# Norm statistics computed at the end of the layer before, in an eight-layer fp32 kernel

## The chip, the cores and the metric

One core of one Trainium2 chip. The metric is device time of one execution, in microseconds (us); the figure of a kernel is the median of its runs. All of x, 4 batches of 512 tokens with 128 features, stays in on-chip memory from the first load to the store.

## What is computed

Eight layers in a row, each on the normalised x and added to it; only the norm and the order of the layers matter here:

```python
def _layernorm(x, axis=-1, eps=1e-05):
    m = jnp.mean(x, axis=axis, keepdims=True)
    v = jnp.var(x, axis=axis, keepdims=True)
    return (x - m) / jnp.sqrt(v + eps)
...
    x = L0_attn_a_x                                  # (4, 512, 128)
    x = x + _L0_attn_a_ref(_layernorm(x, axis=-1), ...)   # la: attention, 16 heads, bias from a small network
    x = x + _L0_ffn_ref(_layernorm(x, axis=-1), ...)      # lb: 8 experts that choose tokens
    x = x + _L0_attn_b_ref(_layernorm(x, axis=-1), ...)   # lc: linear attention, with a norm of its own inside
    x = x + _L0_ffn_ref(_layernorm(x, axis=-1), ...)      # ld: as lb
    x = x + _L1_attn_a_ref(_layernorm(x, axis=-1), ...)   # le: selective scan, normalises once more, adds its normed input
    x = x + _L1_ffn_ref(_layernorm(x, axis=-1), ...)      # lf: 32 experts, six to a token
    x = x + _L1_attn_b_ref(_layernorm(x, axis=-1), ...)   # lg: delta rule in chunks
    x = x + _L1_ffn_ref(_layernorm(x, axis=-1), ...)      # lh: as lf
    return x
```

## The kernel before

x lies in `k.x` as 128 partitions (a token each) by 16 tiles by 128 features; four tiles are a batch. A first block loads x with one DMA of 1024 KB and makes constants on GpSimd (POOL). Then each of the eight layers is a block of its own, with a program for each engine: SP issues loads and stores, PE is TensorE, DVE VectorE, ACT ScalarE. A block ends in a barrier of all engines, so a layer's weight loads are issued by SP behind the barrier. A last block stores x with one DMA. Their tags are la to lh, as in the listing above, and lead the names of their tiles.

Each layer begins with the same steps, the class `Norm`. `statistics` (L149 to L154): DVE runs bn_stats on 16 tiles, bn_aggr on 16 tiles, and adds eps to the variances; a `link` between the groups makes DVE wait for its own last write. `scalar_sqrt` (L158): ACT takes the root, for which it loads its table of that function first. `normalise` (L168, L170): DVE takes the reciprocal and writes the 16 tiles of `xn`. `tensor` (L181): PE transposes them batch by batch into four banks as soon as four tiles are there. `scalar_copy` (L188): ACT copies each bank to `xnT`. In le these steps are written out (L1354 to L1367), with a second variance and its root for the norm of the normed x; ACT's L1270 spreads an identity, and L1275 takes the place of the copies and needs the gains from the last load of the layer.

What follows in each head: in lb and ld L877, the logits of the gate, from all of `xnT`; in lc L1091, which also waits for all seven loads; in lf and lh L1897, the logits, and then the first products with the experts' weights (L1885 to L1887); in lg PE begins with L2257, which waits for all loads, and transposes `xn` only then. In la DVE has, between the statistics and `normalise`, a short chain for the bias: L477 to L481 (magnitude and sign of the distances), ACT's logarithm ahead of L481, and ACT's Relu (L430) behind it; POOL meanwhile clears `la_stack` (L361).

`idle_products` (L48) are bf16 products on the identity into a bank that nobody reads. PE does 16 of them at the start of lb and ld and 14 at the start of lf and lh, and others later in lb, ld, le and lg.

The end of each layer adds its result to x. la (L564), le (L1439) and lg (L2252): DVE adds a bank of 128x512 per batch as PE completes it. lb and ld: a loop over the eight experts, four passes with two experts each, and in each expert 16 scalar_tensor_tensor on a tile (L860). lc: its inner norm (statistics, L1075, L1077), times gamma (L1079), added to x (L1080), each over all 16 tiles. lf and lh: one add per batch (L1849, `add_acc`), three of them inside the loop over the units of experts, the last at the end.

## Time and profile before

| what | value |
| --- | --- |
| runs of the kernel before | 1674.36, 1665.25, 1674.33 us |
| their median | 1674.33 us |
| span of the profiled execution | 1670.0 us |
| PE busy | 1398.8 us, 84% of the span |
| DVE busy | 1165.6 us, 70% |
| ACT busy | 772.4 us, 46% |
| POOL busy | 731.1 us, 44% |

The profile holds one execution. Its span runs from its first instruction to the end of its last; it has no run time of its own beside that, so the span stands 4.3 us under the median of the three runs. A busy share is a mean over eight layers with different limits; to judge a seam between two layers one needs the timeline there. In rows of the timeline the numbers are the start, the busy time, the engine and line, what is written from what, how many, and in brackets the engine's idle time ahead of it and what ended it. SPq is SP's queue: the moment of a DMA's issue.

### The profile page before, as it was taken

The page shows a single profiled execution, that of the slowest core. Times are in us where ns is not written, and L with a number is a line of the kernel's source. Part 1 is how long each engine was busy: PE and PEld are TensorE (multiplying, and loading weights), DVE is VectorE, ACT ScalarE, POOL GpSimd, SP SyncE. Part 2 cuts the span into 40 slices and gives each one's busy share as a digit, 9 for nine tenths or more (in the row PEclk, how much of TensorE's full clock was granted, in tenths as well). Part 3 has the DMA queues.
Part 4 walks back from the last instruction along what each step waited for, and adds up shares of the span by engine and source line. Part 5 has one row for each costly group of instructions (what it writes and reads, how often), then busy time and mean ns, then how long its engine had stood idle before and what let it go on. Part 6 is the DMA issues. An engine that isn't in the chain of part 4 may idle for free. (4 is left out here: it accounts for less than half of the span.)

```text
span 1670.0 us, 26904 instructions
## 1 busy us (share of the span) xinstructions
PE 1398.8 (84%) x9143; PEld 946.9 (57%) x9143; DVE 1165.6 (70%) x2854; ACT 772.4 (46%) x1410; POOL 731.1 (44%) x921
## 2 busy tenths in 40 slices
PE   4799999956996539997799899889997777599998
PEld 3333323234885326884477677667884377376886
DVE  5877777556556675557889799778775754769776
ACT  2277767740222221225877575445554411064654
POOL 3833423024652026630088788046674051006665
PEclk9599999987998859998899999899997899789999
DMA  1244240000010000101011111544540000164554
GB/s 42 63 104 144 78 140 24 2 26 12 27 38 12 1 25 14 38 26 19 23 39 41 37 40 31 200 119 125 133 133 14 0 1 1 23 219 123 138 131 107
DMA packets 77883, 104.77 MB, mean 63 GB/s; under 512 B 25184, under 2 KB 43120, under 8 KB 77232
## 3 DMA queue, kind: packets, MB, share of 16 engines
q1 hardware_dynamic: 77760, 103.23, 21.6%
q8 instruction: 65, 1.06, 0.3%
q14 instruction: 58, 0.48, 0.1%
HBM read 92.81 MB, written 10.39 MB: 62 GB/s over the span
## 5 line engine op out<-in xcount | busy, mean ns | idle before, releaser
L526 DVE CUSTOM_DVE_ANT_1 la_neg<-bank,la_table 128x512 f32<-128x512 f32 x256 | 166.4, 688 | 45.2 <-PE bank L617 44.6
L1699 POOL TENSOR_TENSOR lh_h_low<-lh_hidden,lh_h_high 128x512 fp32r<-128x512 f32 x84 | 111.2, 1325 | 153.9 <-ACT lh_h_high L1732 153.7
L1412 DVE TENSOR_TENSOR_SCAN le_h<-le_keep,bank 128x512 f32<-128x512 f32 x128 | 152.2, 1209 | 25.7 <-issue 21.3
L1497 PEld LDWEIGHTS bank<-le_diag,le_dtxT 128*128 128x128 f32 x1024 | 125.6, 191 | 57.9 <-issue 41.7
L1699 POOL TENSOR_TENSOR lf_h_low<-lf_hidden,lf_h_high 128x512 fp32r<-128x512 f32 x84 | 111.2, 1325 | 106.1 <-ACT lf_h_high L1732 105.1
L1497 PE MATMUL bank<-le_diag,le_dtxT 128*128 128x128 f32 x1024 | 132.4, 277 | 21.2 <-DVE le_h L1412 13.6
L453 ACT ACTIVATE la_probT<-bank 128x512 f32<-128x512 f32 x256 | 135.7, 606 | 13.7 <-PE bank L636 11.6
L1722 ACT ACTIVATE bank<-bank 128x512 f32<-128x512 f32 x144 | 83.7, 581 | 60.5 <-PE bank L1887 58.8
L48 PE MATMUL bank<-ident 128*128 128x512 bf16 x168 | 52.2, 480 | 63.2 <-DVEq L830 40.5
L1255 POOL TENSOR_TENSOR le_hc<-le_h,le_c_row 128x512 f32<-128x512 f32 x64 | 81.3, 1270 | 31.8 <-issue 22.3
L1345 ACT ACTIVATE le_keep<-le_dt,le_A 128x512 f32<-128x512 f32 x128 | 87.1, 711 | 17.5 <-DVE le_h L1412 17.5
L1258 POOL TENSOR_TENSOR le_hc<-le_hc 128x512 f32<-128x512 f32 x64 | 81.2, 1269 | 7.2 <-DVE le_hc L1420 2.3
L1324 ACT ACTIVATE le_diag<-ident,le_bT 128x128 f32<-128x128 f32 x192 | 60.9, 389 | 46.1 <-PE bank L1497 46.1
L636 PE MATMUL bank<-la_bias_parts,la_spread 96*32 96x512 bf16 x1024 | 81.1, 394 | 0.0
L1732 ACT ACTIVATE lf_h_high<-lf_hidden 128x512 fp32r<-128x512 f32 x84 | 52.8, 629 | 46.8 <-DVE lf_hidden L1870 46.1
L1732 ACT ACTIVATE lh_h_high<-lh_hidden 128x512 fp32r<-128x512 f32 x84 | 52.8, 629 | 46.8 <-DVE lh_hidden L1870 46.0
L1862 DVE SCALAR_TENSOR_TENSOR xn<-bank,lh_weight 128x512 f32<-128x512 f32 x72 | 49.7, 690 | 34.5 <-ACT bank L1722 23.0
L1862 DVE SCALAR_TENSOR_TENSOR xn<-bank,lf_weight 128x512 f32<-128x512 f32 x72 | 49.7, 690 | 34.2 <-ACT bank L1722 23.0
L617 PE MATMUL bank<-la_qkT 48*128 48x512 bf16 x256 | 66.9, 412 | 7.5 <-DVE la_nmax L526 7.2
L48 PEld LDWEIGHTS bank<-ident 128*128 128x128 bf16 x168 | 19.1, 119 | 94.0 <-issue 42.1
L647 PE MATMUL bank<-la_probT,la_v 128*32 128x512 f32 x512 | 67.4, 601 | 3.7 <-ACT la_mixT L466 3.5
L417 POOL COPY la_v<-xn 128x128 f32<-128x128 f32 x16 | 4.7, 293 | 149.6 <-PE bank L647 149.6
(578 smaller groups left out, 3687.6 us busy)
## 6 DMA issues: line engine op xcount, KB each, us to landing
lf_weight<-lf_scratch SPq DMA_DIRECT2D x128, 128.0 KB, 3.0
lh_weight<-lh_scratch SPq DMA_DIRECT2D x128, 128.0 KB, 3.1
le_c_row<-le_scratch SPq DMA_DIRECT2D x32, 256.0 KB, 3.1
la_table<-la_scratch SPq DMA_DIRECT2D x4, 1792.0 KB, 7.1
lf_weight<-lf_scratch SPq DMA_DIRECT2D x64, 64.0 KB, 2.2
lh_weight<-lh_scratch SPq DMA_DIRECT2D x64, 64.0 KB, 2.2
la_bias_parts<-la_scratch_parts SPq DMA_DIRECT2D x12, 248.0 KB, 6.1
lb_w1s<-in_L_ffn_w_dram SPq DMA_DIRECT2D x8, 256.0 KB, 2.8
```

The lines of the kernel that those rows point to most:

```text
L453: act.activation(probT[:, u % NPT, :], k.bank[RING1 + u % RING2][:], ACT.Exp).then_inc(exped, 1)
L526: dve.tensor_tensor_reduce(out=neg[:, u % 2, :].rearrange("p (c i) -> p c i", i=P), in0=k.bank[u % RING1][:].rearrange("p (c i) -> p c i", ...
L636: last = pe.matmul(k.bank[RING1 + u % RING2][i * CG:(i + 1) * CG, :], spread[:], bias_parts[:, n // B % 2, 2 * hp + e, w:w + T], start=Fal ...
L1255: pool.tensor_tensor(hc[:, p % PAIRS, 1, :], h[:, (2 * p + 1) % UN, :], c_row[:, blk % ROWS, :], ALU.mult).then_inc(pool_weighed, 1)
L1258: pool.tensor_tensor(hc[:, p % PAIRS, 0, :], hc[:, p % PAIRS, 0, :], hc[:, p % PAIRS, 1, :], ALU.add).then_inc(paired, 1)
L1345: act.activation(keep[:, q % UN, :], dt_[:, c, g * G2 + bb, :], ACT.Exp, scale=A[:, c, n:n + 1]).then_inc(keep_ready, 1)
L1412: dve.tensor_tensor_scan(h[:, i, :], keep[:, i, :], k.bank[4 + q % 2][:], 0.0, ALU.mult, ALU.add).then_inc(scanned, 1)
L1497: last = pe.matmul(k.bank[4 + q % 2][:, j * P:(j + 1) * P], dtxT[:, (g * G2 + bb) * TPB + j, c, :], diag[:, d % DIAGS, j, :], start=True, ...
L1699: pool.tensor_tensor(h_low[:, u % RING, :], hidden[:, u % RING, :], h_high[:, u % RING, :].bitcast(F32), ALU.subtract)\
L1722: act.activation(k.bank[v % GB][:], k.bank[v % GB][:], ACT.Silu).then_inc(silu_ready, 1)
L1732: act.activation(h_high[:, u % RING, :], hidden[:, u % RING, :], ACT.Copy).then_inc(h_high_ready, 1)
L1862: dve.scalar_tensor_tensor(gated[:, n % 2, :], sl, 1.0 if t < ET else ALPHA, weight[:, n % WR, :], ALU.mult, ALU.mult)\
```

## The change

The statistics of a layer's norm are computed at the end of the layer before it. `Core` now owns `stats`, `mv`, `vare`, `std` and `rstd` (each of the last three with two rows, the second for le). After a batch's add, each layer calls `batch_statistics` (four bn_stats, four bn_aggr, with links); after the last batch `variances` (two operations), ACT's `roots` on both rows at once, `inverse_roots` (a reciprocal on both rows, and `moved`, minus the mean times the inverse root, for the last four tiles). ACT loads its root table with `load_sqrt` in la, lc, le and lf between other work near the end, and in lb and ld behind the loop. In the new layer DVE normalises 12 tiles, and ACT, with `scalar_last`, the four of the last batch. The idle products at the start of lb, ld, lf and lh are taken out. In lb and ld the last two experts are taken out of the loop so that the last one can carry the statistics; in lc the inner norm's last steps go batch by batch. x is loaded in four parts, and the first block does la's statistics. lh stores each chunk of x in its loop, or at its end for the last, and the last block is gone.

```diff
+    def batch_statistics(self, dve, link, b):
+        for t in range(b * TPB, (b + 1) * TPB):
+            last = dve.bn_stats(self.stats[:, t, :], self.x[:, t, :])
+        link(last)
+        for t in range(b * TPB, (b + 1) * TPB):
+            last = dve.bn_aggr(self.mv[:, t, :], self.stats[:, t, :])
+        link(last)
+    def variances(self, dve, var_ready):
+        dve.tensor_scalar(self.vare[:, 1, :], self.mv[:, :, 1], 1.0 + LN_EPS, LN_EPS * LN_EPS, ALU.mult, ALU.add)
+        dve.tensor_scalar(self.vare[:, 0, :], self.mv[:, :, 1], LN_EPS, None, ALU.add).then_inc(var_ready, 1)
+    def load_sqrt(self, act):
+        act.activation(self.table[:], self.eps[:], ACT.Sqrt)
+    def roots(self, act, var_ready, std_ready):
+        act.wait_ge(var_ready, 1)
+        act.activation(self.std[:], self.vare[:], ACT.Sqrt).then_inc(std_ready, 1)
+    def inverse_roots(self, dve, std_ready):
+        dve.wait_ge(std_ready, 1)
+        dve.reciprocal(self.rstd[:], self.std[:]).then_inc(std_ready, 1)
+        dve.wait_ge(std_ready, 2)
+        dve.scalar_tensor_tensor(self.moved[:], bcast(self.mv[:, NT - TPB:NT, 0], (0, 2), (2, TPB)), -1.0, self.rstd[:, :, NT - TPB:NT], ALU.mult, ALU.mult)
...
 class Norm:
+    def scalar_last(self, act, dst=None, i=0):
         k = self.k
+        dst = k.xn if dst is None else dst
+        for j in range(TPB):
+            t = NT - TPB + j
+            act.activation(dst[:, t, :], k.x[:, t, :], ACT.Identity, bias=k.moved[:, i, j:j + 1], scale=k.rstd[:, i, t:t + 1]).then_inc(self.last_ready, 1)
+    def vector(self, dve):
         k = self.k
-        dve.wait_ge(self.std_ready, 1)
-        link(dve.reciprocal(self.rstd[:], self.std[:]))
-        for j in range(NT):
+        for t in range(NT - TPB):
...
     def tensor(self, pe, src=None, ready=None):
         for g in range(B):
-            pe.wait_ge(ready, 4 * (g + 1))
+            if g < B - 1:
+                pe.wait_ge(ready, 4 * (g + 1))
+            else:
+                pe.wait_ge(self.last_ready, TPB)
...
 @@ la, DVE; le and lg alike @@
                 dve.tensor_tensor(xb, xb, k.bank[4 + g][:], ALU.add).then_inc(added, 1)
+                dve.wait_ge(added, g + 1)
+                k.batch_statistics(dve, link, g)
+            k.variances(dve, norm.var_ready)
+            k.inverse_roots(dve, norm.std_ready)
...
 @@ lb and ld, PE's start and DVE's loop @@
-            k.idle_products(pe, 16, 7)
             norm.tensor(pe)
...
-            with dve.Fori(0, E // 2) as i:
+            with dve.Fori(0, E // 2 - 1) as i:
+                expert(i, 0, False)
+                expert(i, 1, False)
+            expert(E // 2 - 1, 0, False)
+            expert(E // 2 - 1, 1, True)
...
 @@ lc, DVE @@
-            link(dve.tensor_tensor(r[:], r[:], bcast(gam[:, 0:1], (0, NT), (1, D)), ALU.mult))
-            dve.tensor_tensor(k.x[:], k.x[:], r[:], ALU.add)
+            for b in range(B):
+                for t in range(b * TPB, (b + 1) * TPB):
+                    last = dve.tensor_scalar(r[:, t, :], r[:, t, :], mv2[:, t, 0:1], rstd2[:, t:t + 1], ALU.subtract, ALU.mult)
+                link(last)
+                tiles = slice(b * TPB, (b + 1) * TPB)
+                link(dve.tensor_tensor(r[:, tiles, :], r[:, tiles, :], bcast(gam[:, 0:1], (0, TPB), (1, D)), ALU.mult))
+                link(dve.tensor_tensor(k.x[:, tiles, :], k.x[:, tiles, :], r[:, tiles, :], ALU.add))
+                k.batch_statistics(dve, link, b)
...
 @@ le, ACT's start @@
-            act.activation(both_std[:], both[:], ACT.Sqrt).then_inc(norm.std_ready, 1)
+            norm.scalar_last(act, z2, 1)
...
 @@ lf and lh: SP's loop, add_acc, PE's start @@
+                if out is not None and c and s == LAG + 4 + WR:
+                    store_x(c - 1)
...
                 dve.tensor_tensor(xc, xc, k.bank[7][:], ALU.add).then_inc(acc_used, 1)
+                if out is None:
+                    dve.wait_ge(acc_used, c + 1)
+                    k.batch_statistics(dve, link, c)
...
-            k.idle_products(pe, 14, 4)
             norm.tensor(pe)
...
 @@ the first block @@
-                sp.dma_start(k.x[:], a["L0_attn_a_x"].rearrange("b (j p) d -> p (b j) d", p=P)).then_inc(x_loaded, 16)
-                sp.wait_ge(x_loaded, 16)
+                for b in range(B):
+                    sp.dma_start(k.x[:, b * TPB:(b + 1) * TPB, :], a["L0_attn_a_x"][b].rearrange("(j p) d -> p j d", p=P)).then_inc(x_loaded[b], 16)
+            @block.vector
+            def _(dve):
+                link = Link(dve, counted)
+                for b in range(B):
+                    dve.wait_ge(x_loaded[b], 16)
+                    k.batch_statistics(dve, link, b)
+                k.variances(dve, var_ready)
+                k.inverse_roots(dve, std_ready)
```

DVE at the end of lb and the start of lc, in the kernel before; the branches stand where one block ends and the next begins:

```order
L854 COPY lb_y<-bank 128x512
L860 SCALAR_TENSOR_TENSOR x<-bank,lb_gate,x 128x128 x16
L863 REGISTER_ALU
L846 REGISTER_ALU
L846 COMPARE_AND_BRANCH
L695 UNCONDITIONAL_BRANCH
L1040 UNCONDITIONAL_BRANCH
L149 BN_STATS lc_stats<-x 128x6 x16
L152 BN_AGGR lc_mv<-lc_stats 128x2 x16
L154 TENSOR_SCALAR lc_vare<-lc_mv 128x16
L168 RECIPROCAL lc_rstd<-lc_std 128x16
L170 TENSOR_SCALAR xn<-x,lc_mv,lc_rstd 128x128 x16
```

The same place in the changed kernel, from the last batch's adds on (the three batches ahead of it look alike):

```order
L890 SCALAR_TENSOR_TENSOR x<-bank,lb_gate,x 128x128 x4
L60 BN_STATS stats<-x 128x6 x4
L63 BN_AGGR mv<-stats 128x2 x4
L68 TENSOR_SCALAR vare<-mv 128x16
L69 TENSOR_SCALAR vare<-mv 128x16
L81 RECIPROCAL rstd<-std 128x32
L83 SCALAR_TENSOR_TENSOR moved<-mv,rstd 128x8
L721 UNCONDITIONAL_BRANCH
L1089 UNCONDITIONAL_BRANCH
L188 TENSOR_SCALAR xn<-x,mv,rstd 128x128 x12
```

The bn_stats and bn_aggr stood behind the branch and now stand ahead of it, four and four behind each batch's adds; the reciprocal goes with them, and four of the 16 `xn` tiles have left DVE.

ACT at the end of ld and the start of le, before:

```order
L695 UNCONDITIONAL_BRANCH
L1263 UNCONDITIONAL_BRANCH
L1267 ACT_TABLE_LOAD
L1267 ACTIVATE le_both_std<-le_both 128x32
L1270 ACTIVATE le_spread<-ident 32x2048 x3
L1275 ACTIVATE xnT<-bank,le_lngb 128x512 x4
```

and in the changed kernel, where `table` and `std` are the tiles that `Core` owns:

```order
L73 ACT_TABLE_LOAD
L73 ACTIVATE table<-eps 128x1
L77 ACTIVATE std<-vare 128x32
L721 UNCONDITIONAL_BRANCH
L1320 UNCONDITIONAL_BRANCH
L183 ACTIVATE le_z<-x,moved,rstd 128x128 x4
L1326 ACTIVATE le_spread<-ident 32x2048 x3
L1331 ACTIVATE xnT<-bank,le_lngb 128x512 x4
```

The table load and the root are ahead of the branch now, and the four tiles of `le_z` stand ahead of the spread.

PE from the end of la to the gate's logits of lb, before:

```order
L214 UNCONDITIONAL_BRANCH
L865 UNCONDITIONAL_BRANCH
L48 MATMUL bank<-ident 128x512 x16
L181 MATMUL bank<-ident,xn 128x128 x16
L870 MATMUL bank<-ident,lb_gw 128x8
L877 MATMUL bank<-lb_gwT,xnT 128x8 x16
```

and in the changed kernel, with its own line numbers:

```order
L235 UNCONDITIONAL_BRANCH
L906 UNCONDITIONAL_BRANCH
L202 MATMUL bank<-ident,xn 128x128 x16
L910 MATMUL bank<-ident,lb_gw 128x8
L917 MATMUL bank<-lb_gwT,xnT 128x8 x16
```

The 16 idle products between the branch and the transposes are gone, and nothing has taken their place.

## Rows read from the trace of the kernel before

**Rows 1.** Timeline across the barrier from lb to lc: start, length, engine, line
```profile
516.97 4.23 DVE L860 SCALAR_TENSOR_TENSOR x<-bank,lb_gate,x 128x128 f32<-128x128 f32 x16 [1.32 <-PE bank L949]
...
521.64 0.34 SPq L1012 DMA_DIRECT2D lc_wqv<-in_L_attn_b_Wq_dram  x1
...
521.68 3.19 DVE L149 BATCH_NORM_STATS2 lc_stats<-x 128x6 f32<-128x128 f32 x16 [0.49 <-PEq L695]
...
524.91 1.17 DVE L152 BATCH_NORM_AGGREGATE lc_mv<-lc_stats 128x2 f32<-128x6 f32 x16
...
525.85 0.43 SPq L1014 DMA_DIRECT2D lc_bet<-in_L_attn_b_beta_dram  x1
...
526.11 0.17 DVE L154 TENSOR_SCALAR lc_vare<-lc_mv 128x16 f32<-128x16 f32 x1
...
526.86 4.19 DVE L170 TENSOR_SCALAR xn<-x,lc_mv,lc_rstd 128x128 f32<-128x128 f32 x16
...
531.80 1.41 PEld L1091 LDWEIGHTS bank<-lc_wqv,xnT 128*128 128x128 f32 x4
```

**Rows 2.** DMA issues of two short windows, lc and le: KB each, us to landing
```profile
lc_bet<-in_L_attn_b_beta_dram SPq DMA_DIRECT2D x1, 64.0 KB, 3.5
...
le_lngb<-in_L_attn_a_ln_b_dram SPq DMA_DIRECT2D x1, 0.5 KB, 2.4
```

**Rows 3.** Timeline of the head of le
```profile
760.51 0.34 SPq L1211 DMA_DIRECT2D le_win<-in_L_attn_a_w_in_dram  x1
...
766.49 0.43 SPq L1221 DMA_DIRECT2D le_lngb<-in_L_attn_a_ln_b_dram  x1
...
771.18 2.12 ACT L1275 ACTIVATE xnT<-bank,le_lngb 128x512 f32<-128x512 f32 x3
```

**Rows 4.** Timeline of the start and the end of lg
```profile
1274.20 0.47 PE L2257 MATMUL bank<-ident,lg_w 128*128 128x128 f32 x1 [9.02 <-DMA lg_gc<-in_L_attn_b_g_dram]
...
1450.01 0.69 DVE L2252 TENSOR_TENSOR x<-x,bank 128x512 f32<-128x512 f32 x1 [0.19 <-PE bank L2392]
```

**Rows 5.** One line's instructions, ACT's Identity with two pointers: ns min, median, max
```profile
L1342 ACT ACTIVATE x<-x,le_shift,le_grow x16: 477/478/484, 832.5 to 860.2; 128x128 f32<-128x128 f32 x16
```

**Rows 6.** The page's DMA issues: KB each, median us to landing
```profile
lb_w1s<-in_L_ffn_w_dram SPq DMA_DIRECT2D x8, 256.0 KB, 2.8
```

**Rows 7.** Timeline of the first block and the head of la
```profile
0.86 0.90 SPq L2405 DMA_DIRECT2D x<-in_L_attn_a_x_dram  x1
...
7.21 1.28 ACT L158 ACT_TABLE_LOAD   x1 [7.21 <-PEq L2402]
...
9.00 5.22 POOL L361 MEMSET la_stack<- 128x6144 bf16 x1
...
11.68 2.57 DVE L154 TENSOR_SCALAR la_vare<-la_mv 128x16 f32<-128x16 f32 x1
...
18.84 1.24 ACT L430 ACTIVATE la_probT<-la_probT,la_b1c,la_w1c 32x1024 f32<-32x1024 f32 x1 [1.36 <-DVE la_probT L481]
```

**Rows 8.** Timeline of the seams la to lb and lc to ld, in parts
```profile
347.35 0.69 DVE L564 TENSOR_TENSOR x<-x,bank 128x512 f32<-128x512 f32 x1 [0.20 <-PE bank L679]
...
360.23 4.26 PE L877 MATMUL bank<-lb_gwT,xnT 128*128 128x8 f32 x32 [0.58 <-ACT xnT L188]
...
583.65 2.29 DVE L1080 TENSOR_TENSOR x<-x,lc_r 128x2048 f32<-128x2048 f32 x1
...
597.66 6.01 PE L877 MATMUL bank<-ld_gwT,xnT 128*128 128x8 f32 x32 [0.62 <-ACT xnT L188]
```

**Rows 9.** Timeline across the barrier from le to lf
```profile
1055.71 0.69 DVE L1439 TENSOR_TENSOR x<-x,bank 128x512 f32<-128x512 f32 x1 [1.10 <-PE bank L1541]
...
1066.65 4.05 PE L1897 MATMUL bank<-lf_gwT,xnT 128*128 128x32 f32 x32
```

**Rows 10.** Timeline of the end of the program
```profile
1664.47 0.41 SPq L2438 DMA_DIRECT2D out_dram<-x  x1
```

**Rows 11.** Busy time by engine, granted clock, DMA share, GB/s, early in lf
```profile
1070.50:1073.00 2.50, 2.50 (x7) 2.02 (x8) 1.43 (x7) 1.88 (x2) 0.00 (x0) 0.50 1.02 415
```

More of the change, by code:

```diff
@@ L33, in __init__ @@
         self.eps = self.sb("eps", [P, 1])
+        self.stats = self.sb("stats", [P, NT, 6])
+        self.mv = self.sb("mv", [P, NT, 2])
+        self.vare = self.sb("vare", [P, 2, NT])
+        self.std = self.sb("std", [P, 2, NT])
+        self.rstd = self.sb("rstd", [P, 2, NT])
+        self.table = self.sb("table", [P, 1])
+        self.moved = self.sb("moved", [P, 2, TPB])
         self.token_weights = None
@@ L473, in _ @@
             link = Link(dve, order)
-            norm.statistics(dve, link, k.x)
             dve.wait_ge(rel_ready, 1)
@@ new lines, in expert @@
+            def expert(i, s, statistics):
+                e = i * 2 + s
+                dve.tensor_copy(gate[:], gates[:, bass.ds(e, 1), :].rearrange("p e j -> p (e j)")).then_inc(gate_ready, 1)
+                for n in range(B):
+                    dve.wait_ge(turned, e * B + n + 1)
+                    dve.tensor_copy(place[:, n, :], k.bank[3 + n % 2][:].bitcast(BF16)[:, 0:T]).then_inc(place_ready, 1)
+                dve.wait_ge(y_done, e + 2)
+                dve.tensor_copy(y[:], k.bank[5][:].rearrange("p (n d) -> p n d", d=D)).then_inc(y_ready, 1)
+                dve.wait_ge(gate_ready, e + 1)
+                for n in range(B):
+                    dve.wait_ge(out_ready, e * B + n + 1)
+                    for j in range(TPB):
+                        t = n * TPB + j
+                        last = dve.scalar_tensor_tensor(k.x[:, t, :], k.bank[OUT_BANKS[n]][:, j * D:(j + 1) * D], gate[:, t:t + 1],
+                                                        k.x[:, t, :], ALU.mult, ALU.add)
+                    last.then_inc(out_added, 1)
+                    if statistics:
+                        dve.wait_ge(out_added, e * B + B + n + 1)
+                        k.batch_statistics(dve, link, n)
+                dve.wait_ge(out_added, e * B + B + B)
@@ L1155, in sem @@
             return k.sem(f"{tag}_{name}")
[L1157 to L1160 removed]
+        norm = Norm(k, tag)
         grow = sb("grow", [P, NT])
@@ L1348, in _ @@
                     build(d)
+            k.load_sqrt(act)
+            k.roots(act, norm.var_ready, norm.std_ready)
         @block.vector
@@ L1439, in _ @@
                 dve.tensor_tensor(xv, xv, k.bank[4 + g % 4][:], ALU.add).then_inc(added, 1)
+                dve.wait_ge(added, g + 1)
+                k.batch_statistics(dve, link, g)
+            k.variances(dve, norm.var_ready)
+            k.inverse_roots(dve, norm.std_ready)
         @block.tensor
@@ L1690, in _ @@
                     sp.dma_start(weight[i * P // rows:(i + 1) * P // rows, n % WR, :], row).then_inc(loaded_weight[n % WR], 16)
+            if out is not None:
+                store_x(B - 1)
+                sp.wait_ge(x_stored, 16 * B)
         @block.gpsimd
@@ L1752, in _ @@
             round_hidden(U - 1)
+            if out is None:
+                k.load_sqrt(act)
             copy_acc(B - 1)
+            if out is None:
+                k.roots(act, norm.var_ready, norm.std_ready)
         @block.vector
@@ L1878, in _ @@
             add_acc(B - 1)
+            if out is None:
+                k.variances(dve, norm.var_ready)
+                k.inverse_roots(dve, norm.std_ready)
         @block.tensor
@@ L2251, in _ @@
                 xv = k.x[:, b * TPB:(b + 1) * TPB, :].rearrange("p j d -> p (j d)")
-                dve.tensor_tensor(xv, xv, k.bank[b][:], ALU.add)
+                link(dve.tensor_tensor(xv, xv, k.bank[b][:], ALU.add))
+                k.batch_statistics(dve, link, b)
+            k.variances(dve, norm.var_ready)
+            k.inverse_roots(dve, norm.std_ready)
         @block.tensor
```

163 lines of the change are left out of this document (70 added, 93 removed).

## The prediction

> **What bounds the kernel now.** I read the page first: no engine fills the span, and the eight layers stand one behind the other, each closed by a barrier of all engines. The change touches only the seams between them, so I went to the timeline around every barrier, to see in each which engine finishes last before it and what the first long piece of PE work behind it waits for. The moment at which SP issues the first load of a layer stands for the barrier; where no row shows it, it lies some 0.3 us behind DVE's last instruction.
>
> The seam from lb to lc is the pattern [rows 1]. DVE adds the last expert until 521.20; the barrier is at 521.64; 16 bn_stats (3.19) and 16 bn_aggr (1.17) follow; from the start of the variance to the start of xn another 0.75 us go by (variance, ACT's root, reciprocal); then 16 xn tiles of 4.19. So DVE alone carries the first 9.4 us of a layer, and ends the layer ahead of it as well. That is the point on which everything turns: statistics moved from behind a barrier to ahead of it stay on DVE's path, unless DVE had gaps there or something else ran late behind the barrier.
>
> The second limit is the loads, which SP issues only after the barrier. In lc the last of seven goes out at 525.85 [rows 1] and lands 3.5 us later [rows 2], at 529.35, which is barrier + 7.7; PE's L1091 waits for all seven, yet its first weight load starts at 531.80 [rows 1], so they have 2.45 us to spare. In le the last load is issued at 766.49 [rows 3] and takes 2.4 [rows 2]: barrier + 8.4, against L1275's start at + 10.67 [rows 3]. In lg PE already waits for the loads, its 9.02 us of idle time up to 1274.20 [rows 4]. A head that gets shorter can gain only down to these marks.
>
> **The change part by part.** Three prices are used at every seam. *Statistics of a batch:* four bn_stats at 3.19/16 plus the first one's fill, 0.86; four bn_aggr in the same way, 0.35; two links of 0.03 and one behind: 1.30 us [rows 1]. *The end chain:* two variances, ACT's root over 128x32, a reciprocal over 128x32, and `moved`: the 0.75 of today [rows 1], 0.1 more for the second variance, 0.1 for the wider reciprocal and some 0.2 for `moved`: 1.15 us. *The head:* DVE starts xn some 0.1 us after the barrier (a little more in the experts' layers) instead of 5.2, and does 12 tiles, 12/16 of 4.19 = 3.15; ACT's four tiles, at 478 ns each [rows 5], take 1.9 beside them. At a bare seam (four batches ahead, head shortened by 5.2 plus 1.05) this is 5.2 + 1.15 against 6.25: next to nothing gained or lost. Only gaps and late partners make a difference, seam by seam:
>
> - *Start, +1.4 (−2.1 to +3.5).* A 256 KB load lands in 2.8 us [rows 6], so the first part of x is there at about 4.1; DVE then runs 4 x 1.27 + 1.15 to 10.3, and the barrier moves from 7.21 to 10.7: +3.5. In the layer DVE no longer has statistics ahead of L478, but POOL clears la_stack from barrier + 1.8 to + 7.0, and L154, 0.17 us elsewhere [rows 1], took 2.57 and ended with that memset [rows 7]. I expect L478 to be held in the same way: L478, L479 and L481, at today's durations, then end at + 9.4, and the Relu behind them, today at 18.84 [rows 7] or barrier + 11.6, starts at + 9.5: 2.1 come back. Were L478 not held, 5.6 would; were nothing gained, +3.5 would stay. The Trainium skill, "SBUF — State Buffer", section "SBUF: two separate sides", says that a DVE instruction in a two-port mode and a GpSimd instruction exclude each other, the first holding the ports to its end. By that rule L478 waits for the memset and the seam costs +1.4; without it the seam gains 2.1. The one trace row that bears on it, L154, agrees.
> - *la to lb, +1.0 (+0.3 to +1.9).* Ahead of la's last add DVE idled only 0.20 us [rows 8]: adds at 0.89 apart, 3.36 in all, become 4 x 1.99 (0.69 and 1.30) + 1.15, and the barrier comes 5.8 later. In lb, L877 ended at 364.49 [rows 8], barrier + 16.2. Now the last xnT copy is at about + 6, and L877 takes 4.3 to 6.0: 11.35 in the middle, 4.8 back.
> - *lb to lc, +4.0 (+2.7 to +4.0).* DVE is the last engine in lb, and the last expert's 16 adds (4.23) are full: barrier + 6.4. In lc, xnT would be ready near + 5.7, but L1091 then waits for the loads at + 7.75, where its weight load started at + 10.15 before: 2.4 back. The lower end has lc's loads land 1.3 us sooner.
> - *lc to ld, +1.4 (+0.7 to +2.5).* The same tail, and the norm inside lc is split: two 128x2048 operations of 2.29 (L1080 is the second [rows 8]) become eight of 0.69, +0.95, with more links: barrier + 7.6. Back: L877's end at 603.67 [rows 8], barrier + 17.5, comes to about + 11.35, 6.15.
> - *ld to le, +4.1 (+3.2 to +4.1).* Barrier + 6.4. In le, ACT's own work ahead of L1275 (four tiles, then the spread) is done a microsecond before the loads are complete at + 8.4 [rows 2, 3]: L1275 gains 2.3 and not 6.25.
> - *le to lf, 0.0 (−1.2 to +4.4).* Here the tail has gaps: DVE idles 1.10 us ahead of the last add [rows 9] and as much ahead of the others, so four times 1.99 against a spacing of 1.79, and the end chain in place of nothing, add only 3.2 in all (1.30 for the last batch, 1.15, and some 0.2 in each of three gaps). L1897 ended at 1070.70 [rows 9], barrier + 14.0, and now ends near + 10.3 (xnT by + 6.2, its own 4.05): 3.7 back, −0.5. Inside lf's loop three batches of statistics run on DVE in the units that also turn the accumulator; DVE is nearly full in these, idle in the next ones: +0.5, between nothing and 3 x 1.27 = 3.8.
> - *lf to lg, +2.5.* Only the last batch is left at the end: 1.30 + 1.15 = 2.45. Nothing comes back, as lg's first PE instruction waits for loads issued after the barrier [rows 4].
> - *lg to lh, +0.7 (0 to +1.8).* From the first add at 1450.01 [rows 4] DVE is full: 4 x 1.99 + 1.15 ends at 1459.15 instead of 1454.42, +4.7; L1897 gives back 4.0, as in lf.
> - *End, −2.8 (−3.5 to −2.0).* One 1024 KB store after a barrier, issued at 1664.47 with the span ending at 1670.0 [rows 10], becomes a 256 KB store behind the last add: 2.8 [rows 6] instead of 5.5, and no barrier ahead of it, less what the issue itself takes. The three earlier stores lie in SP's queue among the weight loads of lh, which run ahead of their use.
>
> ACT's table loads (1.28 each [rows 7]) move to the tails, where ACT waits for PE ahead of its last copies: nothing; without that cover each would cost its 1.28. Sum: 1.4 + 1.0 + 4.0 + 1.4 + 4.1 + 0.0 + 2.5 + 0.7 − 2.8 = **+12.3 us**, with ends +2.6 and +22.7. The profiled execution has a span of 1670.0, 4.3 under the median of the runs, 1674.33; I take the sum to hold for both: 1674.33 + 12.3 = **1686.6 us**.
>
> **The rivals.** *Hidden statistics (faster):* if the tails had room for them, each of the seven seams would lose 6.2 us of head and pay only the last batch, 2.4, and the start and end 2.1 and 2.8: −31, so 1643. For it: le's gaps [rows 9] and lf's loop. Against: in five of the seven tails DVE is the engine that ends, and three heads meet the loads. *Colder TensorE (slower by over 1%):* the change takes away the 16 or 14 idle products at the start of the four expert layers. In ld L877 took 6.01 us, though the products stood ahead of it, in lb 4.26 [rows 8]. If without them all four heads run at the lower level, 1.2 GHz, as lf's early products do today for 2.5 us (granted clock 0.50 [rows 11]), lb and ld give back about a microsecond less each and lf and lh as much, 4 in all, their early products cost 1 to 2 more each, and lf's loop pays the full 3.8: 12.3 + 4 + 3 + 3.3 = +23, so 1697. It decides once two of these three come true. Against: the granted clock had fallen behind the products already today. *No difference:* lc's and le's loads land sooner (2.2 by the lower ends above), L478 is not held (3.5), and the four expert heads and lf's loop come out at their lower ends (0.7 + 0.7 + 1.2 + 0.7): 12.3 − 9.0 = +3.3, so 1678. For it: each price at a head is a middle between a warm and a cold PE. Against: three things have to fall on the same side. The change does what it says in any of these: statistics are outside the heads by the order of the instructions.
>
> **How the numbers follow.** The forecast as worked out has 0.55, no difference 0.19, the colder engine 0.18, hidden statistics 0.08. About 1%, 16.7 us, is what a measurement of this kernel can tell from no change: faster by more than that are the hidden statistics alone, 0.08; slower by more is the colder engine and the forecast's upper edge, 0.20; within 1% is the rest, 0.72. The range leaves out the hidden statistics and the worst of the colder engine: from 1668 (the lower end of the sum and run-to-run differences below) to 1697.
>
> **What would show it.** In the profile of the changed kernel: bn_stats ahead of every barrier, and DVE the last engine in la, lb, lc, ld and lg with the barrier 5 to 7 us later in each layer's own time; L1091 of lc and L1275 of le waiting for a DMA at barrier + 7.7 and + 8.4; lg's first PE instruction still at + 8; L477 to L479 of la ending with POOL's memset; the last store some 2.8 us. I am wrong if a tail hides more than its gaps (barriers under 4 us later), if the loads land much sooner, or if L877 and the loops of lf and lh run slower than before.

## The result and the profile after

The changed kernel takes 1691.87 us (median of 4 runs, 1688.96 to 1694.98), the kernel before on the same chip 1669.79 (1664.86 to 1674.36): ratio 1.0129 [1.0098, 1.0161], 21.5 us slower by that ratio. The two profiled executions have spans of 1689.4 and 1670.0, 19.4 apart, and mean granted clocks of 0.908 and 0.924. The forecast was +12.3.

The seams look as foreseen. This is the timeline across the barrier from lb to lc, as in [rows 1]:

```profile
521.20 1.13 DVE L890 SCALAR_TENSOR_TENSOR x<-bank,lb_gate,x 128x128 f32<-128x128 f32 x4 [1.32 <-PE bank L989]
522.36 0.87 DVE L60 BATCH_NORM_STATS2 stats<-x 128x6 f32<-128x128 f32 x4
523.27 0.38 DVE L63 BATCH_NORM_AGGREGATE mv<-stats 128x2 f32<-128x6 f32 x4
...
531.12 0.17 DVE L68 TENSOR_SCALAR vare<-mv 128x16 f32<-128x16 f32 x1
...
531.41 0.23 ACT L77 ACTIVATE std<-vare 128x32 f32<-128x32 f32 x1 [14.63 <-DVE vare L69]
...
532.48 0.34 SPq L1057 DMA_DIRECT2D lc_wqv<-in_L_attn_b_Wq_dram  x1
532.51 1.65 ACT L183 ACTIVATE xn<-x,moved,rstd 128x128 f32<-128x128 f32 x4 [0.88 <-PEq L721]
532.53 3.16 DVE L188 TENSOR_SCALAR xn<-x,mv,rstd 128x128 f32<-128x128 f32 x12 [0.30 <-PEq L721]
...
535.23 0.43 SPq L1059 DMA_DIRECT2D lc_bet<-in_L_attn_b_beta_dram  x1
...
538.87 0.73 PEld L1151 LDWEIGHTS bank<-lc_wqv,xnT 128*128 128x128 f32 x4 [1.56 <-DMA lc_bet<-in_L_attn_b_beta_dram]
```

A batch of statistics takes 0.87 and 0.38 and a few hundredths of links, the chain from L68 to the barrier 1.36, and the head begins with `xn` at once. From the start of the last expert's adds to the barrier it is 11.28 us, against 4.67 in [rows 1]. ACT's root waited 14.63 us for DVE: its table load lay under that wait. L1151 waits 1.56 us for the last load, which was issued at barrier + 2.75 and not at + 4.21 as in [rows 1]: the issue of the third load held SP for 1.88 us before, 0.42 now. In the view of DMA issues it lands after:

```profile
lc_bet<-in_L_attn_b_beta_dram SPq DMA_DIRECT2D x1, 64.0 KB, 3.6
```

So L1151 starts at barrier + 6.4, where + 7.75 was foreseen. In le and lg the loads are the limit too, against [rows 3, 4] (the last two rows are the first add of lg's tail and the first load behind it):

```profile
774.55 0.34 SPq L1268 DMA_DIRECT2D le_win<-in_L_attn_a_w_in_dram  x1
...
782.96 1.45 ACT L1331 ACTIVATE xnT<-bank,le_lngb 128x512 f32<-128x512 f32 x2 [1.07 <-DMA le_lngb<-in_L_attn_a_ln_b_dram]
...
1285.08 0.43 SPq L2130 DMA_DIRECT2D lg_wo<-in_L_attn_b_Wo_dram  x1
...
1290.12 0.47 PE L2332 MATMUL bank<-ident,lg_w 128*128 128x128 f32 x1 [10.31 <-DMA lg_gc<-in_L_attn_b_g_dram]
...
1466.81 0.69 DVE L2324 TENSOR_TENSOR x<-x,bank 128x512 f32<-128x512 f32 x1 [0.20 <-PE bank L2467]
...
1476.33 0.31 SPq L1709 DMA_DIRECT2D lh_gw<-n_L_ffn_gate_weight_dram  x1
```

In the kernel before, the issue of the same load of lg took longer, and those behind it went out later:

```profile
1268.01 1.30 SPq L2059 DMA_DIRECT2D lg_wo<-in_L_attn_b_Wo_dram  x1
```

The head of la, which answers to [rows 7]:

```profile
10.63 0.35 SPq L338 DMA_DIRECT2D la_w1c<-in_L_attn_a_w_rpe_dram  x1
...
12.20 1.11 POOL L380 TENSOR_SCALAR_AFFINE_SELECT la_turn<-la_turn 128x128 f32<-128x128 f32 x1
...
13.26 5.75 POOL L382 MEMSET la_stack<- 128x6144 bf16 x1
...
13.88 5.67 DVE L501 TENSOR_SCALAR la_mixT<-la_mixT 32x1024 f32<-32x1024 f32 x1
...
20.83 1.24 ACT L452 ACTIVATE la_probT<-la_probT,la_b1c,la_w1c 32x1024 f32<-32x1024 f32 x1 [5.55 <-DVE la_probT L503]
22.12 0.13 PEld L596 LDWEIGHTS bank<-la_probT,la_w 32*16 32x16 f32 x2 [22.12 <-ACT la_probT L452]
```

One instruction of 0.69 us (the same one in the kernel before) lasts 5.67 and ends half a microsecond behind POOL's memset. And the head of lf, which answers to [rows 9]:

```profile
1070.56 0.34 SPq L1709 DMA_DIRECT2D lf_gw<-n_L_ffn_gate_weight_dram  x1
...
1072.25 0.31 PE L1962 MATMUL bank<-ident,lf_gw 32*128 32x32 f32 x1 [6.49 <-DMA lf_gw<-n_L_ffn_gate_weight_dram]
...
1072.49 3.67 PE L202 MATMUL bank<-ident,xn 128*128 128x128 f32 x16
...
1075.96 6.88 PE L1968 MATMUL bank<-lf_gwT,xnT 128*128 128x32 f32 x32
...
1082.64 0.77 PE L1957 MATMUL bank<-lf_x_high,lf_wu_high 128*128 128x512 f32 x1
```

L1968 takes 6.88 us where the same line took 4.05 [rows 9]. The windows by stage (busy time and count of PE, PEld, DVE, ACT and POOL, then granted clock, DMA share, GB/s) say why: 0.50 is the lower level, 1.2 GHz, and it holds from the transposes through L1968 into the first products:

```profile
1071.00:1076.00 5.00, 3.75 (x18) 3.69 (x19) 3.73 (x13) 3.80 (x10) 0.00 (x0) 0.50 0.70 167
1076.00:1083.00 7.00, 7.00 (x34) 7.00 (x34) 1.81 (x3) 3.08 (x6) 0.00 (x0) 0.50 0.95 358
1083.00:1090.00 7.00, 7.00 (x22) 5.49 (x22) 5.64 (x36) 4.62 (x8) 0.00 (x0) 0.68 1.04 426
```

The kernel before, in the stretch that holds its transposes' end and the same line of logits:

```profile
1063.00:1071.00 8.00, 6.89 (x51) 6.09 (x50) 5.59 (x17) 5.71 (x10) 0.00 (x0) 0.92 0.98 396
```

The clock falls a second time, at the first turn of lf's accumulator, where PE waits 2.5 us for ACT in both kernels. The first row is from the changed kernel, the second the same product in the kernel before:

```profile
1159.43 0.77 PE L2015 MATMUL bank<-lf_h_high,lf_wd_high 128*128 128x512 f32 x1 [2.49 <-ACT xn L1798]
...
1146.33 0.47 PE L1944 MATMUL bank<-lf_h_high,lf_wd_high 128*128 128x512 f32 x1 [2.50 <-ACT xn L1736]
```

The granted clock is 0.50 from 1159.4 to 1162.0 in the changed kernel and 1.00 from 1146.3 to 1148.0 in the one before. In lh it is the same: this product takes 0.77 behind a wait of 2.50 in the changed kernel, and 0.47 behind 2.51 before.

The end of the program, against [rows 10]:

```profile
1685.94 0.69 DVE L1915 TENSOR_TENSOR x<-x,bank 128x512 f32<-128x512 f32 x1 [4.77 <-PE bank L2028]
1686.65 0.40 SPq L1726 DMA_DIRECT2D out_dram<-x  x1
```

From the last add's start to the end of the span it is now 3.4 us. All of it as a ledger of the two profiled executions, in us, after less before, with the prediction's own parts in brackets. A tail ends with the barrier behind the layer (the start counts as one), a head with the first long piece of PE's work (ACT's L1331 in le), a middle is what lies between:

| layer | head | middle | tail |
| --- | --- | --- | --- |
| start | | | +3.4 [+3.5] |
| la | −1.4 [−2.1] | +1.5 [0] | +5.95 [+5.8] |
| lb | −5.0 [−4.8] | −0.2 [0] | +6.6 [+6.4] |
| lc | −4.0 [−2.4] | −0.6 [0] | +7.9 [+7.6] |
| ld | −6.3 [−6.15] | −0.4 [0] | +6.6 [+6.4] |
| le | −2.3 [−2.3] | −1.15 [0] | +3.3 [+3.2] |
| lf | −1.75 [−3.7] | +2.5 [+0.5] | +2.4 [+2.45] |
| lg | −1.15 [0] | +0.9 [0] | +4.9 [+4.7] |
| lh | −2.1 [−4.0] | +2.9 [0] | −3.0 [−2.8] |
| sum | −24.0 [−25.45] | +5.4 [+0.5] | +38.0 [+37.25] |

### The profile page after: what moved, and what is told of

Same layout as the page of the kernel before. It is cut to its first block and busy times, and to the rows that moved or that the text cites. A ratio compares the mean times of both kernels' runs of the same rounds, so it can differ in the third digit from the quotient of the medians.

```text
span 1689.4 us, 26797 instructions
## 1 busy us (share of the span) xinstructions
PE 1391.8 (82%) x9083; PEld 950.6 (56%) x9083; DVE 1169.0 (69%) x2843; ACT 787.0 (47%) x1449; POOL 731.6 (43%) x921
## 5 line engine op out<-in xcount | busy, mean ns | idle before, releaser
L55 PE MATMUL bank<-ident 128*128 128x512 bf16 x108 | 34.6, 491 | 47.4 <-DVEq L859 40.5
L801 POOL TENSOR_SCALAR lb_pick<-lb_number,lb_own 128x128 bf16<-128x128 f32 x120 | 69.7, 603 | 0.8
```

## The experiments

The tails are settled by the ledger. Open was what kept the heads from giving back more, and the 7 us by which the prediction fell short. Theory C: TensorE's lower level in the heads, where the products on the identity are gone. Theory P: POOL's memset in la. Theory W: the waits for loads in lc, le and lg. Rivals stand with each run. Ratios are to the kernel before, on the same chip. "Logits" below is the line that is L1968 after and L1897 before, in the order lf, lh.

**The products taken out of the kernel before** (e1).

```diff
-            k.idle_products(pe, 16, 7)
             norm.tensor(pe)
...
-            k.idle_products(pe, 14, 4)
             norm.tensor(pe)
```

> The kernel before, without the idle products at the start of lb, ld, lf and lh and with nothing else changed. Theory C (the changed kernel lost some 7 us because TensorE runs at its lower level in the heads of lf and lh once these products are gone): L1897 takes about 6.9 us instead of 4.0 in both layers and the first products behind it go 0.43 apart instead of 0.23 for some time, 3 to 5 us for each of the two layers; lb's L877 may take 6.0 instead of 4.3, ld's is at 6.0 already: 7 to 12 us slower in all. Rival R (TensorE falls to the lower level there in any case, since it idles in the longer tails; the products do nothing): within 2 us of before.

Measured: 1.0012 [0.9984, 1.0040]. Logits 3.8 and 6.9 us; the gate's line in lb and ld 7.0 and 7.0, against 4.26 and 6.01 [rows 8]. Three of the four lines are colder, lf's is not, and the expected 7 to 12 us are not there: C falls in the form that these products alone hold the clock up.

**Products at the ends of the layers of the changed kernel** (e2): behind the last products of la, lc, le and lg PE keeps working while DVE does the last statistics; in lc it starts them once DVE is through with batch 1 (`warm`).

```diff
+            k.idle_products(pe, 24, 0)
...
+            pe.wait_ge(warm, 1)
+            k.idle_products(pe, 16, 0)
...
+            k.idle_products(pe, 20, 0)
...
+            k.idle_products(pe, 14, 7)
```

> The changed kernel with idle products on TensorE at the end of la, lc, le and lg, ahead of the barrier, where it idles while DVE does the statistics (24, 16, 20 and 14 of them). Theory C: L1968 takes 4 to 5 us instead of 6.9 in lf and lh and the first products go 0.23 apart sooner; 6 to 8 us faster than the changed kernel, so some 14 us slower than before. Rival R: no difference to the changed kernel, 21 us slower than before, or one or two more where a count of products outlasts the tail.

Measured: 1.0080 [1.0049, 1.0111], 8 us under the changed kernel by the ratios, with intervals that overlap, while the span is 0.9 us longer than the changed kernel's; logits 6.9 and 6.9, lf 212.6 and lh 213.0 us from barrier to barrier, as in the changed kernel (212.7, 213.0). The timeline of PE and the windows, end of le and head of lf:

```profile
1066.62 4.48 PE L55 MATMUL bank<-ident 128*128 128x512 bf16 x20
1073.28 0.24 PE L1969 MATMUL bank<-ident,lf_gw 32*128 32x32 f32 x1 [2.18 <-DMA lf_gw<-n_L_ffn_gate_weight_dram]
...
1076.63 6.87 PE L1975 MATMUL bank<-lf_gwT,xnT 128*128 128x32 f32 x32
```

```profile
1066.60:1071.00 4.40, 4.40 (x22) 1.86 (x20) 3.90 (x21) 0.23 (x1) 0.00 (x0) 1.00 0.00 0
1073.30:1076.60 3.30, 2.98 (x17) 2.70 (x18) 2.56 (x8) 2.65 (x7) 0.00 (x0) 0.73 0.91 236
1076.60:1083.40 6.80, 6.80 (x35) 6.80 (x33) 1.72 (x3) 2.85 (x5) 0.00 (x0) 0.50 0.90 324
```

The clock is at its upper level up to the barrier and falls in the head, behind 2.18 us without work and the transposes with their gaps. So C does not hold either in the form that products ahead of the barrier are enough.

**The store by chunk alone, in the kernel before** (e3): `layer_moe_tokens` takes `out`, and SP stores a chunk of x as soon as it is added.

```diff
+            def store_x(c):
+                sp.wait_ge(acc_used, c + 1)
+                sp.dma_start(out[c].rearrange("(j p) d -> p j d", p=P), k.x[:, c * TPB:(c + 1) * TPB, :]).then_inc(x_stored, 16)
...
-                sp.dma_start(out.rearrange("b (j p) d -> p (b j) d", p=P), k.x[:]).then_inc(stored, 16)
```

> The kernel before with only the store of lh changed: each chunk of x is stored in the loop, the last at the end, and the last block is gone. By the sum of the prediction: 2.8 us faster, between 2.0 and 3.5; the last store lands 2.8 us after its issue. Rival: the three earlier stores hold up weight loads of lh in SP's queue, and 1 to 2 us are lost in the loop: 0 to 1.5 us faster.

Measured: 0.9951 [0.9920, 0.9983], 8 us faster, between 3 and 13. The term of −2.8 lies just beyond the near end. From the last add's start to the end of the span it is 3.43 us here, as in the changed kernel, against 6.45: −3.0 in the profile, as in the ledger. The code ahead of lh is that of the kernel before, and yet its logits take 4.0 and 6.9 here.

**la's stack cleared in the first block** (e4): POOL's memset runs beside the load of x, into a tile that is kept for la.

```diff
-        stack = sb("stack", [P, NSLOT, 2, TPB, GH, PARTS, HD], BF16)
+        stack = k.la_stack
...
-            link(pool.memset(stack[:], 0.0))
...
+                link(pool.memset(k.la_stack[:], 0.0))
```

> The changed kernel with la_stack cleared by POOL in the first block instead of at the start of la. Theory P (DVE's L501 is held by POOL's memset, 5.67 us for 0.7): L501 takes 0.7 us, the Relu starts some 6 us behind the barrier instead of 10.2, and la's head gets 4 us shorter: 3 to 4.3 us faster than the changed kernel, 17 to 18 slower than before. Rival: the memset holds the statistics of the first block in the same way, or the head of la is bound by something else by 2 us less: 0 to 1.5 us faster.

Measured: 1.0043 [1.0019, 1.0067]. The timeline of the first block and the head of la:

```profile
2.03 5.22 POOL L2509 MEMSET la_stack<- 128x6144 bf16 x1
...
10.46 0.35 SPq L338 DMA_DIRECT2D la_w1c<-in_L_attn_a_w_rpe_dram  x1
...
13.72 1.40 DVE L498 TENSOR_SCALAR la_mixT<-la_mixT 32x1024 f32<-32x1024 f32 x1
...
17.75 0.12 PEld L593 LDWEIGHTS bank<-la_probT,la_w 32*16 32x16 f32 x2 [17.75 <-ACT la_probT L449]
```

The instruction that took 5.67 us takes 1.40, and PE starts at barrier + 7.3 where it was + 11.5. P is shown, at 4.4 us on the span. By the ratios the changed kernel and this one are 14 us apart; the rest of la is shorter too, by 5.8, at a mean granted clock of 0.95 against 0.93, and this edit does not explain that. Logits 6.9 and 6.9.

**The loads of lc, le and lg issued in la** (e5), behind SP's own work there, into tiles that are kept for them.

```diff
+            k.load_early(sp, ('lc', 'le', 'lg'))
...
-            for i, w in enumerate((Wq, Wk, Wv)):
-                sp.dma_start(w3[:, i, :], w).then_inc(loaded_w, 16)
...
+            sp.wait_ge(loaded_w, 16 * NW)
```

> The changed kernel with the loads of lc, le and lg issued by SP at the end of its work in la, hundreds of microseconds ahead, into tiles that stay reserved until their layer ends. Theory W (these three heads end with loads issued behind the barrier): in lg, PE starts right behind the barrier instead of 8.9 us later and its projections come 5 us sooner; in le, L1331 starts at barrier + 7.4 (ACT's own work) instead of 8.4; in lc the loads now land near barrier + 6, so 0.5 at most. 6 us faster than the changed kernel (5 to 7), the layers lb, lf and lh unchanged. Rival: the heads are bound by DVE, ACT and PE just behind the loads; 0 to 2 us faster.

Measured: 1.0040 [1.0018, 1.0062], 15 us under the changed kernel by the ratios. lg takes 187.3 us instead of 193.1, lc 66.9 instead of 67.9, le 295.8 instead of 296.0. PE in the head of lg, whose barrier is at 1273.9:

```profile
1273.93 0.45 PE L2359 MATMUL bank<-ident,lg_w 128*128 128x128 f32 x1 [3.49 <-PEq L1654]
...
1277.54 3.41 PE L249 MATMUL bank<-ident,xn 128*128 128x128 f32 x16
```

PE starts with the barrier and not 6.9 us behind it. W is shown for lg (−5.8). In lc PE starts at barrier + 5.0 instead of + 6.4, but the layer's −1.0 is no more than it differs by where the loads are left alone (67.9 to 70.4 in the changed kernel, e4 and e7). In le the line L1331 starts at barrier + 7.4 instead of + 8.4, as expected, and the layer is as long as before. lf is 4.9 shorter in this execution, with logits at 4.1, from no edit near it; lh's are at 6.9.

**Both, e4 and e5 together** (e6).

> The changed kernel with la_stack cleared in the first block and with the early loads together. Theories P and W: the gains add, 4.4 us in la's head and 6 in lc, le and lg, 10 us and the part of la that changes from run to run: between 3 us faster and 6 us slower than before. Rival (the statistics ahead of the barriers cost more than the ledger says): 10 or more slower than before.

Measured: 1.0003 [0.9982, 1.0023], as the kernel before. Logits 4.1 and 6.9.

**The products put back at the starts of the four heads** (e7).

```diff
+            k.idle_products(pe, 16, 7)
             norm.tensor(pe)
...
+            k.idle_products(pe, 14, 4)
             norm.tensor(pe)
```

> The changed kernel with the idle products put back at the start of lb, ld, lf and lh: one part of the change undone. Theory C (the products keep TensorE at its upper level in the heads): L1968 takes 4 to 4.5 us instead of 6.9 in lf and lh and the first products behind it go 0.23 apart at once; but the products themselves now lie on the path, 3.2 to 6 us from barrier + 1.7 while xn is ready at + 1.2, so the whole stays within 3 us of the changed kernel. Theory R (the level there depends on when the granted clock last changed, not on these products): L1968 is at 6.9 in one layer at least, and the kernel is 5 to 12 us slower than the changed one.

Measured: 1.0098 [1.0069, 1.0127]: some 5 us under the changed kernel's ratio, with intervals that overlap. Logits 3.7 and 3.7, but the products now stand ahead of `xn`'s transposes and take the time that they save in the heads, which end at barrier + 12.8 and + 12.9 (12.3 and 12.3 in the changed kernel). lf comes to 211.1, lh to 209.9.

**The kernel before with the store, the early stack and lg's early loads** (e8); its edits are those of e3, e4 and, for lg alone, e5.

> The kernel before with what the runs so far point to and with its statistics left where they were: the store by chunk, la_stack cleared in the first block, the loads of lg issued early. Store 2.8 us, la's L154 no longer held 2.4 us, lg's transposes paced by xn from barrier + 6.4 instead of waiting for the loads until + 10.7, 3.7 us: 9 us faster than before (6 to 13). Rival (in the kernel before these waits lie beside other work): only the store's part, 3 us.

Measured: 0.9946 [0.9928, 0.9964], 9 us, as expected in sum. But e3, with the store alone, has 0.9951, so the early stack and loads do not show in the time here. In the profile they do: lg takes 185.1 us, 3.4 less, and la's head 9.2, 2.4 less. Logits 4.1 and 6.9.

**DVE normalises all 16 tiles of the changed kernel** (e9); ACT's four are gone.

```diff
-        for j in range(TPB):
-            t = NT - TPB + j
-            act.activation(dst[:, t, :], k.x[:, t, :], ACT.Identity, bias=k.moved[:, i, j:j + 1], scale=k.rstd[:, i, t:t + 1]).then_inc(self.last_ready, 1)
...
-        for t in range(NT - TPB):
+        for t in range(NT):
```

> The changed kernel with one part undone: DVE normalises all 16 tiles again, ACT none (the end chain stays as it is). By the prediction's price four tiles on DVE are 1.05 us in each head that DVE paces (la, lb, lc, ld, lf, lh): 5 to 6 us slower than the changed kernel, the last transposes of lb, ld, lf and lh 1 us later behind the barrier. Rival T (PE's transposes, 4.0 us for 16 at the lower level, are the pace, and ACT's part is hidden behind them): the last transposes come 0.3 us later at most, and the kernel is 0 to 2 us slower.

Measured: 1.0095 [1.0064, 1.0126], not slower than the changed kernel. Logits 4.1 and 3.8, so the time alone does not settle it: these would hide a loss of 5 us. The heads do. Four more tiles on DVE, a quarter of the 4.19 us of [rows 1] in each, do not show in them: the gate's line starts at barrier + 6.8 in lb (6.7 in the changed kernel), the logits at + 5.3 in lf (5.4) and at + 5.4 in lh (5.4). In lh the lower level comes later, in the products behind the logits:

```profile
1479.68 3.76 PE L1966 MATMUL bank<-lh_gwT,xnT 128*128 128x32 f32 x32
1483.25 0.77 PE L1955 MATMUL bank<-lh_x_high,lh_wu_high 128*128 128x512 f32 x1
```

0.77 is this line at the lower level, as in the changed kernel's lf; at the upper level it takes 0.48 (below).

**Products on both sides of the barriers** (e11): those of e2, and a few in the waits that the heads have anyway (4 in lb and ld, 5 ahead of the gate's weights in lf and lh).

```diff
+            k.idle_products(pe, 4, 7)
             norm.tensor(pe)
...
+            k.idle_products(pe, 5, 4)
             pe.wait_ge(loaded_gw, 16)
```

> The changed kernel with the idle products alone: at the end of la, lc, le and lg and in the waits at the start of lb, ld, lf and lh, with la_stack and the loads as the change has them. Theory C (no stretch without products from the last layer's end to the gate keeps TensorE at its upper level in lf and lh): L1968 at 3.7 us in both, lf and lh some 8 us shorter each between their barriers, 10 to 16 us faster than the changed kernel, so 5 to 11 slower than before. Rival R (the run with all repairs was at the upper level by the moment at which its barriers came): one of the two at 6.9 again, 0 to 8 us faster than the changed kernel.

Measured: 1.0017 [1.0000, 1.0035], 19 us under the changed kernel by the ratios. The timeline of PE and the windows, end of le and head of lf:

```profile
1068.41 4.48 PE L55 MATMUL bank<-ident 128*128 128x512 bf16 x20
1073.18 1.24 PE L55 MATMUL bank<-ident 128*128 128x512 bf16 x5 [0.30 <-PEq L1217]
1074.78 0.25 PE L1971 MATMUL bank<-ident,lf_gw 32*128 32x32 f32 x1 [0.35 <-DMA lf_gw<-n_L_ffn_gate_weight_dram]
...
1077.35 3.66 PE L1977 MATMUL bank<-lf_gwT,xnT 128*128 128x32 f32 x32
1080.84 0.48 PE L1965 MATMUL bank<-lf_x_high,lf_wu_high 128*128 128x512 f32 x1
```

```profile
1073.20:1077.30 4.10, 3.38 (x22) 2.24 (x23) 3.69 (x13) 3.47 (x9) 0.00 (x0) 1.00 0.59 182
1077.30:1081.00 3.70, 3.70 (x35) 3.70 (x34) 2.23 (x4) 3.66 (x6) 0.00 (x0) 1.00 0.74 191
1081.00:1088.00 7.00, 7.00 (x33) 5.75 (x33) 5.48 (x35) 6.15 (x11) 0.00 (x0) 1.00 1.03 418
```

Nothing in the head is moved by these five products, which end before the gate's weights have landed; the clock stays at 1.00 through the whole head. lf and lh come to 205.0 and 204.9, 7.7 and 8.1 less. In each, 3.2 of it lies in the logits, 1.2 and 0.6 in the transposes ahead of them, 1.9 and 2.3 in the first products, and 1.4 and 1.5 at the first turn of the accumulator, where the clock does not fall here. C is shown in this form for lf and lh: in the changed kernel six of six such heads with products behind the barrier (e7, e10, e11) have logits of 3.7, and eight of twelve without them (the changed kernel, e2, e4, e5, e6, e9) 6.9. In lb and ld the gate's line took 7.0 all the same.

**e4, e5 and e11 together** (e10).

> The changed kernel with la_stack cleared early, the loads of lc, le and lg early, idle products at the end of la, lc, le and lg, and four or five more at the start of lb, ld, lf and lh in the time in which TensorE waits for xn or for the gate's weights. If products at both sides of the barrier are what keeps TensorE at its upper level: L1968 at 4.1 us in lf and in lh, lb and ld at 4 to 4.7, 5 us faster than with the two fixes alone, so 3 to 7 us faster than before. Rival R: one or two of the four heads at the lower level all the same, within 3 us of before.

Measured: 0.9926 [0.9900, 0.9952], 1662.48 us: faster than both kernels, by 12 us than the one before, where 3 to 7 were expected. Logits 3.7 and 3.7, lf 204.2, lh 204.9, lg 187.5. The gate's line takes 3.8 in lb and 7.0 in ld, so not all four heads are warm.

**e8 with more products in its heads** (e12), as the kernel before can carry them.

```diff
-            k.idle_products(pe, 16, 7)
+            k.idle_products(pe, 20, 7)
...
+            k.idle_products(pe, 6, 4)
...
-            k.idle_products(pe, 14, 4)
+            k.idle_products(pe, 16, 4)
```

> The kernel before, its statistics behind the barrier, with every repair that the other runs point to: the store by chunk, la_stack cleared early, the loads of lg early, and more idle products at the start of lb, ld (20 for 16), lf and lh (6 ahead of the gate's weights, 16 for 14 behind). It stands against the run of the changed kernel with the same repairs (0.9926 of before), so the difference is the place of the statistics. Theory D (statistics on DVE cost the same on either side of a barrier, and moving them gains only where DVE has gaps): within 4 us of that run, 0.990 to 0.995 of before. Rival: with the repairs the moved statistics are worth 5 us or more, and this one stays at 0.995 to 1.0.

Measured: 0.9945 [0.9922, 0.9968], as e8. Logits 4.2 and 3.7. With the same repairs, but for the early loads of lc and le, which e10 has alone, the version with statistics in the tails (e10) and the one with statistics in the heads (e12) can't be told apart: 3 us by the ratios, give or take 6.

## Why the prediction came out as it did

**The argument held: DVE is at both sides of the barrier.** The start, the seven tails and the end moved as worked out, 38.0 us against 37.25, none off by more than a third of a microsecond. The heads of lb, ld and le came out within 0.2, and the end chain, `xn` split between DVE and ACT and the last store as priced. The hidden statistics (1643) did not come. Two small sums do not come out as written: the terms of le's tail, 1.30, 1.15 and three times 0.2, make 3.05 and not 3.2 (measured 3.3), and + 6 with 4.3 to 6.0 for L877 makes 11.15 in the middle and not 11.35 (measured 11.2 in lb and ld).

**Held, for the reason given: la's chain on DVE waits for the memset.** It was L501 and not the instruction ahead of it that was caught. The Trainium skill, "SBUF — State Buffer", section "SBUF: two separate sides", has a DVE instruction in a two-port mode and a GpSimd instruction exclude each other; the 5.67 us of L501 agree, and so does e4, where it ends half a microsecond behind the shorter memset that is left there. But −2.1 was too much: the memset began at barrier + 2.6 and not + 1.8, because POOL's select ahead of it (L380) took 1.11, up to 0.16 us behind the end of DVE's L499, where the kernel before had it at 0.29 beside the statistics; and the memset took 5.75 itself. Measured −1.4.

**Missed: the heads of lf and lh.** The step "its own 4.05" took the logits over at the duration that they had behind the products. They began 0.8 sooner than foreseen, at barrier + 5.4, but took 6.88 and 6.87; −3.7 and −4.0 became −1.75 and −2.1. The products behind them start 0.43 apart until 1087.5, then 0.23: 4.8 us at the lower level, where the kernel before had the 2.5 of [rows 11], so about 1 us more. It is in the middles, lf's +2.5 against +0.5 and lh's +2.9 against nothing. Most of the rest of these lies at the second fall of the clock, at the first turn of the accumulator, which no part of the prediction had: 1.45 us in lf and 1.5 in lh. That fall is not tied to the place of the statistics, as lf has it in e8 and e12 too (the same product takes 0.65 and 0.58 there), and why it comes in one kernel and not in another is not shown. In lf the loop's statistics themselves were hidden: from the first of its four adds to the last one lf takes 112.83 us, against 112.78 before. These four entries come to 8.75 us over the forecast, more than the 7.1 by which the whole ledger stands over it. Save for the second fall, they are what the rival of the colder TensorE named. Of its three parts one came true at its lower end, the dearer early products, one in half, the heads (2 us less in lf and lh, where it had 1, and nothing in lb and ld: −5.0 and −6.3 against −4.8 and −6.15), and the third, lf's loop, did not. The argument against it, that the clock falls behind the products even in the kernel before, is what failed: there it fell at the end of the logits, for the 2.5 us of [rows 11], here it was down from the transposes on. In time 1686.6 and the rival's 1697 stand about equally far from 1691.87, so the time by itself does not choose between them.

**Missed in the other direction: the loads of lc, and lg.** The price of lc's loads contained a stall of SP of 1.88 us, on one issue, that did not come back, so −2.4 became −3.8 by the prediction's mark, the first weight load (−4.0 by the first product, as in the ledger). lg gave 1.15 where nothing was expected, and for the same reason: its PE does start with the landing of the loads, as foreseen, but SP's issues took 0.87 less for the fifth load and 0.31 less for the last four. Why such an issue is longer in one build is not shown.

**The middles** of la, le and lg differ by +1.5, −1.15 and +0.9 with the same instructions; the code that la has in the kernel before took 335.7 us in e3 and 342.2 in e1, at mean granted clocks of 0.95 and 0.93 between its head and its tail. How often the clock falls in such a stretch differs from one profiled execution to the next, and only these sums show it. That part isn't settled.

**What the 21.5 us are made of** was tried by giving back what was lost, by the ratios: the products on both sides 19 (15.8 of it seen in lf and lh), the early loads 15 (5.8 seen in lg), the early stack 14 (4.4 seen in la's head and the start). Each of these differences is uncertain by 6 to 7 us, and the parts that are not seen at the edit are not shown to come from it: in the ten runs of e1 alone the time goes from 1664.04 us at a mean granted clock of 0.921 to 1688.36 at 0.906. All three together give 34 and not 48, and with all three the order of the statistics makes no difference that these runs can tell. So nothing shows that the change lost by the statistics. It removed 5 to 6 us of DVE work from behind each barrier, under which loads, a memset and TensorE's start had been hidden, and these came to the surface. Not settled: why e3 gains 8 where the store has 3 (la is 5.4 shorter in its profile, with the same code), why e9's lh keeps its level through the logits, at which level lb and ld run in a given execution, and how much of the loss goes with the changed kernel's lower granted clock as a whole (0.907 to 0.910 in its four runs, 0.924 in the profile before).

## What to carry to other kernels

Moving work of the engine that limits both sides of a barrier gains nothing by itself; ask first what stood beside that work at its old place (loads, a clearing memset, products that keep TensorE at its upper level) and move that too. A duration copied from the old trace is that of its old surroundings: price a PE stage whose predecessors are taken away at both levels of the clock. Products ahead of a barrier alone did not keep the clock up here (e2); products on both sides did in lf and lh (e10, e11), and in waits that exist anyway they cost nothing. A difference of a few us between two builds is no proof of an edit: look for it at the edited place in the trace.

## What the runs showed of the hardware

The granted clock stayed at 0.50 in a stretch in which PE was busy for 7.00 of 7.00 us (1076 to 1083 in the changed kernel), and a whole line of logits lies in it. The same unchanged line takes 4.0 or 6.9 us in lh from one kernel to another (before and e3), so one profiled execution doesn't say at which level such a head runs. A wait of 2.5 us at the same place of lf was followed by products at 1.00 in one kernel (before) and at 0.50 in another (after). A DVE instruction of 0.69 us can last 5.67 beside POOL's memset, which began 0.62 ahead of it, and POOL's select 1.11 beside DVE's L499, which began 0.26 ahead of it: the later one ended 0.54 and 0.16 us behind the earlier.
